# Late rows of a mixture of experts fetched and added earlier, and a graph layer's normalisation done tile by tile

**Profiler page.** The page is one execution under the profiler, slowest core; times in us unless marked ns, Lnnn a source line. Parts: engine busy times, 40 slices in busy tenths (PEclk is TensorE's granted clock), DMA queues, the critical chain, the costliest instruction groups (busy, mean ns, idle before and its releaser), DMA issues.

```text
span 2144.5 us, 35976 instructions
## 1 busy us (share of the span) xinstructions
PE 2088.0 (97%) x13282; PEld 1950.4 (91%) x13282; DVE 1494.2 (70%) x3173; ACT 1121.4 (52%) x3000; POOL 870.8 (41%) x700
## 2 busy tenths in 40 slices
PE   8887999998999999999999999999999999999998
PEld 7775666677799999999999999999999999999997
DVE  8767889664466777777666777777677677776676
ACT  4544666624444555555545555555455555554464
POOL 0000000201254555555544555555545555555461
PEclk9898999989999999999999999999999999999999
DMA  6001998940121111222111111221111112221110
GB/s 216 1 29 38 324 326 314 287 156 1 67 87 64 63 64 64 68 102 83 64 64 64 64 64 63 95 93 65 63 63 64 64 63 79 101 74 63 60 45 24
DMA packets 89161, 201.15 MB, mean 94 GB/s; under 512 B 8196, under 2 KB 12580, under 8 KB 88985
## 3 DMA queue, kind: packets, MB, share of 16 engines
q1 hardware_dynamic: 86746, 196.28, 26.8%
q0 software_dynamic: 2240, 2.57, 0.5%
HBM read 196.31 MB, written 2.51 MB: 93 GB/s over the span
## 4 chain that ended last, share of the span: by engine, by line
PE 92%; DVE 4%; DMA 1%; POOL 1%; ACT 1%; issue 1%; SPq 0%; DVEq 0%; POOLq 0%; ACTq 0%
PE PS L54 82%; PE PS L53 5%; PE PS L57 4%; DMA YH<-y_rows,IH 1%; DMA X<-in_x 0%; DVE SM L107 0%; POOL SM L60 0%; DVE X L60 0%; POOL YL L125 0%; DVE OHs L68 0%; POOL YH L125 0%; DVE JU L66 0%; DVE OHd L69 0%; DVE SM L60 0%; ACT EE L88 0%
## 5 line engine op out<-in xcount | busy, mean ns | idle before, releaser
L54 PE MATMUL PS<-ZH,WS 128*128 128x314 f32 x4096 | 946.5, 311 | 0.0
L54 PEld LDWEIGHTS PS<-ZH,WS 128*128 128x128 f32 x4096 | 692.3, 189 | 0.0
L54 PE MATMUL PS<-ZL,WS 128*128 128x314 f32 x2048 | 626.2, 306 | 0.0
L60 DVE TENSOR_TENSOR ACC<-ACC,PS 128x314 f32<-128x314 f32 x1008 | 476.5, 477 | 196.7 <-PE PS L54 186.8
L54 PEld LDWEIGHTS PS<-ZL,WS 128*128 128x128 f32 x2048 | 387.6, 189 | 0.0
L60 POOL TENSOR_TENSOR WS<-RAW,WS 128x512 fp32r<-128x512 f32 x256 | 326.5, 1297 | 116.1 <-ACT WS L88 116.1
L60 POOL TENSOR_TENSOR ZS<-ZS,ZQ 128x628 f32<-128x628 f32 x128 | 198.5, 1551 | 230.6 <-ACT ZQ L88 230.4
L60 POOL TENSOR_TENSOR ML<-MF,MH 128x400 fp32r<-128x400 f32 x124 | 130.9, 1055 | 364.1 <-ACT MH L88 364.1
L88 ACT ACTIVATE ZH<-PS,g1T 128x628 fp32r<-128x628 f32 x128 | 100.6, 786 | 313.5 <-PE PS L54 313.5
L88 ACT ACTIVATE EE<-EE,SM 125x100 f32<-125x100 f32 x640 | 233.5, 377 | 0.1
L88 ACT ACTIVATE MF<-PS 128x400 f32<-128x400 f32 x128 | 64.7, 506 | 315.6 <-PE PS L53 315.6
(11 more groups left out here) (355 smaller groups left out, 3557.7 us busy)
## 6 DMA issues: line engine op xcount, KB each, us to landing
RAW<-in_L_ffn_wz_w SPq DMA_DIRECT2D x66, 1024.0 KB, 6.6
RAW<-in_L_ffn_w SPq DMA_DIRECT2D x64, 1024.0 KB, 6.7
RAW<-in_L_ffn_Wq_w SPq DMA_DIRECT2D x32, 1024.0 KB, 8.4
CB<-c_rows SPq DMA_DIRECT2D x32, 195.3 KB
RAW<-in_L_gnn_W SPq DMA_DIRECT2D x4, 1024.0 KB, 16.6
RAW<-in_L_ffn_Wkv_w SPq DMA_DIRECT2D x4, 1024.0 KB, 15.8
RAW<-in_L_ffn_Wk_T SPq DMA_DIRECT2D x2, 1024.0 KB, 17.6
WB<-w_rows SPq DMA_DIRECT2D x6, 273.4 KB
```

The costliest lines, as they stand in the source:

```text
L54: return self.q.matmul(o, l, r, start=start, stop=stop)
L60: return Nothing() if self.q is None else self.q.tensor_tensor(out=o, in0=a, in1=b, op=op)
```

**Starting point.**

- median of 3 runs: 2152.56 us (2147.44 to 2155.94)
- the profiled execution, time: 2146.59 us
- the profiled execution, span: 2144.5 us
- granted TensorE clock, mean: 0.983 of full speed
- TensorE matmul (PE) busy: 2088.0 us, 97%
- VectorE (DVE) busy: 1494.2 us, 70%
- ScalarE (ACT) busy: 1121.4 us, 52%
- GpSimd (POOL) busy: 870.8 us, 41%
- chain that ended last: PE 92%, DVE 4%, DMA 1%, POOL 1%, ACT 1%, issue 1%

**Task.**

```python
x = x + _L0_gnn_ref(_layernorm(x), ...)
x = x + _L0_ffn_ref(_layernorm(x)[None], ...)[0]
x = x + _L1_gnn_ref(_layernorm(x), ...)
x = x + _L1_ffn_ref(_layernorm(x)[None], ...)[0]

# _L0_ffn_ref: 8 experts, top 2, at most 93 rows of 625 each
sel_w, sel_idx = jax.lax.top_k(wm.T, cap)
xg = xf[sel_idx]
h = gelu(einsum('ecd,edh->ech', xg, w1) + b1)
out = einsum('ech,ehd->ecd', h, w2) + b2
of = zeros((T, D)).at[sel_idx.reshape(-1)].add((out * sel_w[..., None]).reshape(-1, D))

# _L1_gnn_ref, one layer (there are two, with relu between)
h = x @ W
msg = h[src] * (dis[src] * dis[dst])[:, None]
out = segment_sum(msg, dst, n) + b      # dis = 1 / sqrt(degree)
```

**Patch.** The five gathers of `YL` start once the last ranking, the row positions and the rows of expert 5 are there, ahead of the wait for the last dispatch; for that `YL` lies in tiles of the ranking which nothing reads any more. Its five adds stand at the start of the last expert (`back_low`). The adds of `YH` (`back_high`) stand ahead of the split of the counts, not behind it. The last `combine` adds and sums rows in one instruction; ScalarE squares the centred rows, GpSimd raises to the power tile by tile, and VectorE normalises tile by tile. The square root of the degree goes into that power. The first aggregation (`pe_first_aggregate`) goes by source tile `j` over all banks instead of by bank over all source tiles, with the product of `GTH` and `GCL` ahead of the one of `GTL` and `GCH`.

```diff
--- before.py
+++ after.py
@@ -992,8 +992,7 @@
         LW = [at(f"LW{k}", [128, 2048], f32r, RAWO + 8192 * k) for k in range(8)]
         XFH = at("XFH", [P, T5, D], f32r, after("HW3"))
         XFL = at("XFL", [P, T5, D], f32r, after("XFH"))
-        YL = at("YL", [P, T5, D], f32, after("HW3"))
-        YH = at("YH", [P, T5, D], f32, after("YL"))
+        YH = at("YH", [P, T5, D], f32, after("HW3"))
         LG = at("LG", [P, T5, 8], f32, after("XFL"))
         GS = at("GS", [P, T5, 8], f32, after("LG"))
         WM = at("WM", [P, T5, 8], f32, after("GS"))
@@ -1009,9 +1008,11 @@
         WMT = at("WMT", [8, 625], f32, after("LT8"))
         WD = at("WD", [P, T5, P], f32, after("WMT"))
         BIGM = at("BIGM", [P, P], f32, after("WD"))
+        YL = at("YL", [P, T5, D], f32, after("c4"))
         io94 = at("io94", [P, CS], f32, after("BIGM"))
         WB = [at("WB0", [P, 625], f32, after("io94")), at("WB1", [P, 625], f32, after("LT8"))]
         JU = at("JU", [P, 2, 626], f16, after("WB0"))
+        assert after("YL") <= after("JU")
         PO2 = at("PO", [P, 2, T5, CS], f32r, after("JU"))
         PT = at("PT", [CS, 2, 625], f32r, after("PO"))
         XGH = at("XGH", [128, 2, 4 * CS], f32r, after("PT"))
@@ -1103,10 +1104,10 @@
             q.wait_ge(*gate_pe.of("lg"))
             load_b2(0)
             q.wait_ge(*mconst.of("zero"))
-            q.dma(yrow[0:1, :], ZR[:, :]).then_inc(s_rows, 16)
+            q.dma(yrow[0:1, :], ZR[:, :]).then_inc(s_wrow, 16)
             q.wait_ge(*gate_a.of("wmt"))
             q.dma(wrow, WMT[:, :]).then_inc(s_wrow, 16)
-            q.wait_ge(s_wrow, 16)
+            q.wait_ge(s_wrow, 32)
             load_row(2)
             for m in range(64):
                 q.wait_ge(*w_used.of(m))
@@ -1134,13 +1135,15 @@
             q.wait_ge(*gate_pe.of("lg"))
             q.fill(ZR[:, :], 0.0).then_inc(*mconst.up("zero"))
             q.wait_ge(*code_v.of("low"))
-            q.wait_ge(s_rows, 16)
+            q.wait_ge(s_wrow, 32)
             q.wait_ge(s_yw[0], 32 * 3)
             q.wait_ge(s_yw[1], 32 * 3)
+            q.wait_ge(*rank_v.of(NE - 1, "po"))
+            for t in range(T5):
+                q.gather(YL[:, t, :], yrow, IL[:, t:t + 1]).then_inc(s_rows, 16)
             q.wait_ge(*ga_mm.of(NE - 1))
-            for Y, index in ((YL, IL), (YH, IH)):
-                for t in range(T5):
-                    q.gather(Y[:, t, :], yrow, index[:, t:t + 1]).then_inc(s_back, 16)
+            for t in range(T5):
+                q.gather(YH[:, t, :], yrow, IH[:, t:t + 1]).then_inc(s_back, 16)
 
         ut_bank = (3, 0, 1, 5, 6)
 
@@ -1456,18 +1459,28 @@
                 after_("two")
                 step(q.stt(IL[:, :], LH[0][:, :], 1000.0, LH[2][:, :], ALU.add, ALU.mult), "low")
 
-            def back():
-                q.wait_ge(s_back, 16 * 2 * T5)
-                for name, Y in (("low", YL), ("high", YH)):
-                    for t in range(T5):
-                        q.wait_ge(*x2_done.of(NE - 2 if name == "low" else "low", t))
-                        q.tt(X[:, t, :], X[:, t, :], Y[:, t, :], ALU.add).then_inc(*x2_done.up(name, t))
+            def back_low():
+                q.wait_ge(s_rows, 16 * T5)
+                for t in range(T5):
+                    q.wait_ge(*x2_done.of(NE - 2, t))
+                    q.tt(X[:, t, :], X[:, t, :], YL[:, t, :], ALU.add).then_inc(*x2_done.up("low", t))
+
+            def back_high():
+                q.wait_ge(s_back, 16 * T5)
+                for t in range(T5):
+                    q.wait_ge(*x2_done.of("low", t))
+                    q.tt(X[:, t, :], X[:, t, :], YH[:, t, :], ALU.add).then_inc(*x2_done.up("high", t))
+
+            def degrees():
+                q.tt(ln2["rd"], dis, dis, ALU.mult).then_inc(*ln_stat.up(2, "dd"))
+                q.wait_ge(*ln_stat.of(2, "dd"))
+                q.rcp(ln2["rd"], ln2["rd"]).then_inc(*ln_stat.up(2, "dr"))
+                q.wait_ge(*ln_stat.of(2, "dr"))
+                q.ts(ln2["rd"], ln2["rd"], 1.0 / D, None, ALU.mult).then_inc(*ln_stat.up(2, "rd"))
 
             def combine(e):
                 for t in range(T5):
                     q.wait_ge(*co_mm.of(e, t))
-                    if e == NE - 1:
-                        q.wait_ge(*x2_done.of("high", t))
                     q.tt(X[:, t, :], X[:, t, :], PS[0:P, 3 + t, :], ALU.add).then_inc(*x2_done.up(e, t))
 
             rest(0)
@@ -1489,6 +1502,7 @@
                 n = 6 * e
                 if e == NE - 1:
                     combine(NE - 2)
+                    back_low()
                 weights(n + 4)
                 gelu(e, 0)
                 weights(n + 5)
@@ -1510,10 +1524,10 @@
                     gathered_T(e + 1)
                 weights(n + 9)
                 if e == NE - 1:
+                    degrees()
+                    back_high()
                     v_counts(q)
-                    back()
                 scale(e)
-            combine(NE - 1)
 
         def pe_moe(q):
             q.wait_ge(s_gw, 16)
@@ -1705,7 +1719,7 @@
         GWH = [at(f"gWH{k}", [128, 4, 512], f32r, after("gTL") + 8192 * k) for k in range(2)]
         assert after("gWH1") <= PW
         GWL = [at(f"gWL{k}", [128, 4, 512], f32r, RAWO + 8192 * slot_of(N_GNN1 + k)) for k in range(2)]
-        ln2 = dict(st=sm(30), mv=sm(10), rs=sm(5))
+        ln2 = dict(xs=sm(5), nm=sm(5), rs=sm(5), rd=sm(5))
         kturn = [RAW[slot_of(N_TK + c)] for c in range(2)]
 
         s_gbias, s_aw1, s_bk, s_aw = sem("s_gbias"), sem("s_aw1"), sem("s_bk"), sem("s_aw")
@@ -1734,8 +1748,9 @@
                 load(q, NFIRST + k)
 
         def g_gnn1(q):
-            q.wait_ge(*x2_done.of(NE - 1, 4))
-            g_layernorm(q, ln2, ln_stat, ln_pow, 2)
+            for t in range(T5):
+                q.wait_ge(*ln_stat.of(2, "e", t))
+                g_power(q, ln2["rs"][:, t:t + 1], ln2["rs"][:, t:t + 1], hm[0:P, 0:1], ln_pow, 2, t)
 
         def a_counts(q):
             q.wait_ge(*w_used.of(chunk(6 * NE - 1)))
@@ -1749,12 +1764,24 @@
                 q.tt(GCL[:, m, :], CT[:, m, :], GCH[:, m, :].bitcast(f32), ALU.subtract).then_inc(*gcl_done.up(m))
 
         def a_gnn1(q):
-            q.wait_ge(*x2_done.of(NE - 1, 4))
-            for t in range(T5):
+            def squares(t):
+                q.wait_ge(*ln_stat.of(2, "m", t))
+                q.act(GU[:, t, :], X[:, t, :], ACT.Square, bias=ln2["nm"][:, t:t + 1], acc=ln2["rs"][:, t:t + 1]).then_inc(*th_done.up("g", "sq", t))
+
+            def high(t):
                 q.wait_ge(*gm_v.of("T", t))
                 q.act(GTH[:, t, :], GU[:, t, :], ACT.Copy).then_inc(*th_done.up("g", 0, t))
+
+            for t in range(3):
+                squares(t)
             q.wait_ge(*key_mm.of("a2"))
             q.act(A2H[:, :, :], PS[:, 0, 0:4 * L].rearrange("p (a b) -> p a b", a=4), ACT.Copy).then_inc(*key_a.up("a2"))
+            high(0)
+            squares(3)
+            high(1)
+            squares(4)
+            for t in range(2, T5):
+                high(t)
             for k in range(2):
                 W = RAW[slot_of(N_GNN1 + k)]
                 q.wait_ge(*landed(N_GNN1 + k))
@@ -1775,24 +1802,48 @@
 
         def v_gnn1(q):
             c = ln2
-            for t in range(T5):
+
+            def total(t):
+                q.wait_ge(*co_mm.of(NE - 1, t))
+                q.wait_ge(*x2_done.of("high", t))
+                q.stt(X[:, t, :], PS[0:P, 3 + t, :], 1.0, X[:, t, :], ALU.mult, ALU.add, acc=c["xs"][:, t:t + 1]).then_inc(*x2_done.up(NE - 1, t))
                 q.wait_ge(*x2_done.of(NE - 1, t))
-                q.stats(c["st"][:, 6 * t:6 * t + 6], X[:, t, :]).then_inc(*ln_stat.up(2, "s", t))
-            for t in range(T5):
-                q.wait_ge(*ln_stat.of(2, "s", t))
-                q.aggr(c["mv"][:, 2 * t:2 * t + 2], c["st"][:, 6 * t:6 * t + 6]).then_inc(*ln_stat.up(2, "a", t))
-            q.wait_ge(*ln_stat.of(2, "a", 4))
-            q.ts(c["rs"], c["mv"][:, 1:10:2], 1e-5, None, ALU.add).then_inc(*ln_stat.up(2, "e"))
-            q.wait_ge(*ln_pow.of(2))
-            q.tt(c["rs"], c["rs"], dis, ALU.mult).then_inc(*ln_stat.up(2, "d"))
-            q.wait_ge(*ln_stat.of(2, "d"))
-            for t in range(T5):
-                q.ts(GU[:, t, :], X[:, t, :], c["mv"][:, 2 * t:2 * t + 1], c["rs"][:, t:t + 1], ALU.subtract, ALU.mult).then_inc(*gm_v.up("T", t))
-            for t in range(T5):
+                q.ts(c["nm"][:, t:t + 1], c["xs"][:, t:t + 1], -1.0 / D, None, ALU.mult).then_inc(*ln_stat.up(2, "m", t))
+
+            def spread(t):
+                q.wait_ge(*th_done.of("g", "sq", t))
+                q.wait_ge(*ln_stat.of(2, "rd"))
+                q.stt(c["rs"][:, t:t + 1], c["rs"][:, t:t + 1], 1e-5 * D, c["rd"][:, t:t + 1], ALU.add, ALU.mult).then_inc(*ln_stat.up(2, "e", t))
+
+            def normed(t):
+                q.wait_ge(*ln_pow.of(2, t))
```

(58 more changed lines are left out.)

**After the run.** The edit hardly moved the run time (-0.42%).

The changed kernel takes 2140.72 us (median of 12 runs, 2136.2 to 2148.19) against 2152.35 us before (12 runs, 2143.33 to 2155.94): a ratio over all these runs of 0.9958, interval 0.9943 to 0.9974, or about 9 us less. When it was run again beside the experiments it took 2145.14 us (10 runs) against 2148.23 us for the kernel before (27 runs), a ratio of 0.9986 (0.9963 to 1.0009), or about 3 us, which is not clear of nothing. The first median flatters the change: seven of its 12 runs took 2136.2 to 2140.93 us at a mean granted clock of 0.984 to 0.986, the other five 2147.14 to 2148.19 us at 0.982, and the median lies at the upper edge of the lower group. Both kernels scatter by some 12 us from run to run, more than the gain, so the stages are compared in the traces.

A forecast was written before the change was run, and what follows sets the result against it. TensorE was taken to bound the kernel nearly everywhere, but not where the change acts. An aggregation start 5.4 us earlier and 2 us off the aggregation and products ahead were put at 7.5 us in all: 2145 us, range 2138 to 2151 us.

The forecast's parts named there:

- The combine 3.2 us earlier: At the last expert's combine: its start moves from 436.5 to 433.3 us, when TensorE's key products end, gaining 3.2 us.
- The aggregation another 2.2 us earlier: At the first aggregation product: start near 442.3 us instead of 447.74 us, 5.4 us earlier including the combine's 3.2 us.
- Its own terms, 8 and 1.2 us behind 433.3 us: From the combine's start to the aggregation: combine and keys take about 8 us, the copies 1.2 us.
- 2 us less in the aggregation and ahead of it: In the aggregation and products ahead of it: the clock, 0.60 before, falls less, taking 2 us off 19.6 us.
- That nothing gives the gain back: Behind the aggregation: TensorE bounds what follows, so the gain of 7.5 us stays whole.
- VectorE in the last expert: Ahead of its weight split: late low rows stall VectorE; some 15 us means about 2156 us; slower by over 0.5%: 0.05.

**Why the prediction came true, and which step of it missed.**

The main cause: the change shortens the way from the last expert's second layer through the first aggregation by 10.8 us (3.4 up to the combine, 4.0 from there to the first aggregation product, 3.4 in the aggregation), and its five early gathers give part of that back, because the last expert's weights land late: 4.5 and 2.0 us in two traces of the changed kernel, and 6.8 us in a trace that differs only by a wait behind that place. Taken off the 10.8 us, this leaves 3.9 to 8.8 us. Two sets of runs measured about 9 us (ratio 0.9958, interval 0.9943 to 0.9974) and about 3 us (ratio 0.9986, interval 0.9963 to 1.0009). A gain of 7.5 us was predicted, a ratio of 0.9965, which lies in both intervals: near, but as a sum in which errors cancel in part, three terms too small and one cost left out, and that is luck. The closeness of 2145 to 2140.72 us says little more: seven of those 12 runs took 2136.2 to 2140.93 us and five 2147.14 to 2148.19 us, and the kernel before had a median of 2152.35 us there and of 2148.23 us beside the experiments.

- **The combine 3.2 us earlier, since only half of the gathers stand behind the last dispatch.** It held: 13.76 us from the last expert's unsplit down products to the combine became 10.36 us, 3.4 us less, and the same 10.36 us in the kernel with the gathers' and adds' part alone. As forecast, TensorE came to the combine from its key products and not from a wait.
- **The aggregation another 2.2 us earlier, since it starts on one tile while others are normalised.** The mechanism held, with the end of the key products as the last thing waited for, and the size was low: the stretch from the combine to the first aggregation product measured 7.29 us for 11.27, so 4.0 us. The forecast let combine and keys take 8 us; at a clock of 1.00 they took 6.1 us (442.98 to 449.1 us). Its own terms, 8 and 1.2 us behind 433.3 us, also add up to 442.5 us and not to the 442.3 us that it used. Each half of the change alone got only 0.9 us there (10.35 and 10.32 us): without the early adds the combine runs at a clock of 0.50, without the tile by tile normalisation TensorE stands for 4.2 us.
- **2 us less in the aggregation and ahead of it, because the wait ahead of the combine would go and the clock stay up.** The size was low, 3.4 us in the aggregation alone, and the reason was wrong. With the gathers put back TensorE stood for 4.2 us ahead of the combine and ran it at a clock of 0.50, and the aggregation still took 16.21 us. With the early adds alone the clock was 1.00 through the combine, and the aggregation took 19.41 us. Two nearer things count about equally. With the new order kept and TensorE made to stand for 4.4 us, the clock was at or near 0.50 for about 3.5 us, and it took 17.70 us: 1.5 us by the clock. The old order took 19.1 to 19.6 us: it needs all five tiles for its first bank, so that where spare products filled the wait ahead of it, only five products ran in the first 2 us, and then the clock fell from 1.00 to 0.50 too. The new order has sixteen products ready per tile.
- **That nothing gives the gain back.** This is the step that failed. From expert 6's first down product with unsplit weights to expert 7's took 27.59 us before, 32.10 and 29.57 us after, 32.21 us with the gathers' and adds' part alone, and 27.60 us with the gathers put back or with the five low ones left out. The prediction had looked at the right place, VectorE in the last expert, for the wrong delay: the low rows' adds at 417.36 us waited for no row. What came late was the weights. The five gathers are now issued from 386.5 us on, 14.0 us ahead of that first product of expert 6, among the loads that the last expert needs next; a load of 1 MB took a median of 14.4 us to land against 6.5 us before, and ScalarE waited 8.8 us for them. Before, the same gathers ran from 396.3 us, 1.2 us behind that product, and the loads that met them were mostly for later blocks: those landed in a median of 16.7 to 17.7 us, and no engine waited for them. Without the low gathers, with all else of the change, the kernel took 2136.85 us, ratio 0.9938, against 2145.14 us with them.

That gathers from GpSimd and loads from SyncE share the sixteen engines is in the DMA view: the gathers' queue took 22.1% of their time from 375 to 425 us. The Trainium skill, "DMA: Bandwidth & Descriptors", section on SWDGE vs HWDGE vs iDMA, says that each DMA engine has sixteen internal queues, that both kinds of DMA feed different ones, and that the engine takes turns between them. The trace agrees: loads issued alongside the gathers still moved, and landed late. The Trainium skill, "TensorE: Matmul & The Clock Gate", Part 1, section "What's actually happening", has half speed as the default, which activity releases; by that rule thin work can lose the clock as a pause does, and the traces agree, with 0.62 and then 0.50 behind five products in 2 us.

What stays open: how much the early gathers cost in a given run and why it differs (2.0 to 6.8 us in the five traces that have them; that it hangs on which loads they meet is not shown); whether this half of the change pays at all, since the tile by tile half alone measured a ratio of 0.9978 (0.9962 to 0.9994), which overlaps both intervals of the whole change; and the 0 to 2.8 us that the traces differ by behind the aggregation, where the granted clock differs between the kernel before and the changed one (0.91 against 0.74 at 520 to 540 us) and no run ties it to the change.

**What to carry to other kernels.**

Moving a transfer off the end of a stage moves its traffic to somewhere else: ask which loads are in flight there and whether their users have slack, not only whether the transfer itself will be in time. Where TensorE waits for tiles that come one by one, go by tile over all PSUM banks instead of by bank over all tiles: it gives more products per tile, and so kept the clock at 1.00 behind a pause of 1.2 us, though not behind one of 4.4 us. The pause itself was shortened by normalising tile by tile. And where two waits lie one behind the other, take them together: each half of this change won 0.9 us of the stretch in which both won 4.0 us.

**What the runs showed of the hardware.**

- Five gathers of 125 rows of 2 KB took 5.8 us of all sixteen DMA engines (the difference of 22.1% and 10.5% of 50 us) and more than doubled the landing time of 1 MB loads beside them (6.3 us to 14.4 and 15.5 us). The engines were fully busy either way, but moved 261 GB/s from 390 to 400 us with the gathers and 362 GB/s without them:

```profile
390.00:400.00 10.00, 10.00 (x56) 7.32 (x55) 5.52 (x6) 5.93 (x13) 3.89 (x3) 1.00 1.05 261
```

```profile
390.00:400.00 10.00, 10.00 (x56) 7.29 (x55) 8.66 (x11) 8.09 (x17) 0.00 (x0) 1.00 1.02 362
```

The first is the changed kernel, the second the one without the low gathers.

- The granted clock fell from 1.00 to 0.50 with no pause ahead of it over 0.4 us, behind 2 us in which TensorE had five products; a pause of 1.2 us behind dense work left it at 1.00, and one of 2.0 us in the kernel before was followed by 0.50.
